# A graph attention layer on one core: the last head as two products of 66 columns, and one comparison in every fourth step on GpSimd

**Trace summary.** One profiled execution on the slowest core, in us unless ns is written; L12 is line 12 of the kernel. 1 busy time (PEld: TensorE's weight loads), 2 busy tenths in 40 slices (PEclk: granted clock), 3 DMA queues, 4 the chain that ended last, 5 costly groups with the idle time before them and its releaser, 6 DMA issues. The chain is left out here.

```text
span 1635.8 us, 55666 instructions
## 1 busy us (share of the span) xinstructions
PE 1565.0 (96%) x25159; PEld 1491.3 (91%) x25159; DVE 1544.3 (94%) x2068; ACT 1498.6 (92%) x1540; POOL 104.9 (6%) x81
## 2 busy tenths in 40 slices
PE   5789999999999999999999999999999999999995
PEld 5778888999999999999999999999999999999995
DVE  6699999999989999999989999999999998999996
ACT  5499999999999999999999999999999998999992
POOL 4000000011000110010100110010100101001101
PEclk9989999999999999999999999999999999999998
DMA  6869799999999999989999889989998989998860
GB/s 185 218 157 222 185 248 223 226 227 246 235 259 241 229 227 268 260 221 211 268 256 239 214 244 271 246 204 248 238 255 233 251 209 267 249 240 216 220 153 15
DMA packets 371248, 369.01 MB, mean 226 GB/s; under 512 B 275904, under 2 KB 301376, under 8 KB 371008
## 3 DMA queue, kind: packets, MB, share of 16 engines
q1 hardware_dynamic: 369968, 364.89, 87.8%
q10 hardware_dynamic: 1040, 0.52, 0.1%
HBM read 293.80 MB, written 4.46 MB: 182 GB/s over the span
## 5 line engine op out<-in xcount | busy, mean ns | idle before, releaser
L1024 PE MATMUL psum<-weights,maskB 128*128 128x132 f16 (+1 forms) x16384 | 1498.8, 219 | 0.0
L1024 PEld LDWEIGHTS psum<-weights,maskB 128*128 128x128 fp8e4 x16384 | 1274.9, 96 | 68.5
L1020 PE MATMUL psum<-weights,edge_cols 128*128 128x264 f16 x4096 | 1118.9, 273 | 20.1 <-DVE maskB L765 20.0
L1025 PE MATMUL psum<-weights,maskB 128*128 128x33 f16 x4096 | 739.0, 180 | 0.0
L903 ACT ACTIVATE below<-hbig,steep 128x1024 fp8e4<-128x1024 f32 x672 | 706.0, 1140 | 32.9 <-DVE maskB L765 31.8
L903 ACT ACTIVATE below<-s_first,steep 128x1024 fp8e4<-128x1024 f32 x672 | 706.5, 1140 | 30.1 <-DVE maskB L765 28.6
L765 DVE TENSOR_TENSOR maskB<-below,edge_cols 128x2048 uint16<-128x2048 uint16 x512 | 623.6, 1218 | 52.7 <-issue 16.9
L1020 PEld LDWEIGHTS psum<-weights,edge_cols 128*128 128x128 fp8e4 x4096 | 399.9, 98 | 22.9 <-issue 15.5
L1025 PEld LDWEIGHTS psum<-weights,maskB 128*128 128x128 fp8e4 x4096 | 397.6, 97 | 0.0
L582 DVE TENSOR_SCALAR region<-region 128x2048 uint8<-128x2048 f32 x256 | 313.5, 1225 | 0.0
L751 DVE TENSOR_SCALAR below<-s_first,negd 128x1024 uint8<-128x1024 f32 x352 | 254.1, 745 | 3.7 <-DMA s_first<-sd_scratch 3.7
(11 more groups left out here) (95 smaller groups left out, 330.4 us busy)
## 6 DMA issues: line engine op xcount, KB each, us to landing
region<-in_adj_dram SPq DMA_DIRECT2D x256, 1024.0 KB, 8.3
s_first<-sd_scratch SPq DMA_DIRECT2D x16, 512.0 KB, 6.7
hbig<-sd_scratch SPq DMA_DIRECT2D x16, 512.0 KB, 6.5
edge_cols<-region SPq DMA_TRANSPOSE x256, 8.2
x_res<-in_x_dram SPq DMA_DIRECT2D x8, 512.0 KB, 7.4
out_dram<-x_res SPq DMA_DIRECT2D x16, 256.0 KB, 6.6
weights<-in_x_dram SPq DMA_DIRECT2D x7, 512.0 KB, 7.1
weights<-in_x_dram ACTq DMA_DIRECT2D x1, 512.0 KB, 4.2
```

Source lines behind the costliest of these rows:

```text
L1020: nc.tensor.matmul(acc_u[it][:, ::2], edge_cols[:, group % 2, j, cols], weights_all[:, k, ::2], start=False, stop=False, skip_group_check= ...
L1024: nc.tensor.matmul(acc[it][:, h::H], mB, w[:, h:4 * H - 1:H], start=False, stop=False, skip_group_check=True)
L1025: last = nc.tensor.matmul(acc[it][:, 2 * H - 1], mB, w[:, 4 * H - 1], start=False, stop=False, skip_group_check=True)
```

**Starting point.**

- median of 3 runs (lowest to highest): 1642.09 us (1637.92 to 1643.47)
- the profiled execution's own time: 1637.46 us
- its span in the trace: 1635.8 us
- busy: TensorE, VectorE, ScalarE, GpSimd: 1565.0, 1544.3, 1498.6, 104.9 us
- mean of one comparison: ScalarE, VectorE: 1140 ns, 745 ns
- granted TensorE clock: 0.992 of full speed

**Reference program.**

```python
h = jnp.maximum(_layernorm(x, axis=-1), 0.0)
h = (h @ W).reshape(n, heads, head_dim)
src = jnp.einsum('nhd,d->nh', h, a[:head_dim, 0])
dst = jnp.einsum('nhd,d->nh', h, a[head_dim:, 0])
e = src[:, :, None] + dst.T[None, :, :]
e = jnp.where(e > 0, e, ALPHA * e)
e = jnp.where(adj[:, None, :] > 0, e, NEG_INF)
attn = jax.nn.softmax(e, axis=-1)
out = jnp.einsum('nhm,mhd->nhd', attn, h).reshape(n, heads * head_dim)
out = (out - mu) / jnp.sqrt(var + LN_EPS) * gamma + beta
return x + out
```

**Modification.** The last head's four column groups (99 and 33 columns before) go as two products of 66. From step 5 on, in the steps with t % 4 == 1, GpSimd makes the comparison of head 1. VectorE makes 10 comparisons in eight steps instead of 11, ScalarE 20 instead of 21, GpSimd 2. GpSimd's reciprocal roots move into the same loop, behind the comparisons.

```diff
--- before.py
+++ after.py
@@ -78,6 +78,7 @@
     PLUS, MINUS = float(0x38), float(0xB8)
     HI = 4
     FLUSH_K = 3
+    POOL_FROM = 5
     FIRST_G = 2
     GIB = 4
     GBLOCKS = NT // GIB
@@ -288,6 +289,7 @@
         edges_turned = [sem(f"edges_turned{i}") for i in range(NROW)]
         signs_made = sem("signs_made")
         below_made = sem("below_made")
+        pool_signs_made = sem("pool_signs_made")
         steep_made = sem("steep_made")
         masks_made = sem("masks_made")
         masks_used = sem("masks_used")
@@ -333,13 +335,17 @@
             eng.wait_ge(flag_made, 1)
             return eng.value_load(flag[0:1, 0:1], min_val=0, max_val=1)
 
+        def pool_signs(t):
+
+            return [1] if t % 4 == 1 and t >= POOL_FROM else []
+
         def dve_signs(t):
 
-            return [0] if t % 2 == 0 or t % 8 == 7 else [0, 1]
+            return [0, 1] if t % 4 == 3 or t % 4 == 1 and t < POOL_FROM else [0]
 
         def act_signs(t):
 
-            return [h for h in range(H) if h not in dve_signs(t)]
+            return [h for h in range(H) if h not in dve_signs(t) + pool_signs(t)]
 
         def over(ap, n):
             return ap.unsqueeze(len(ap.shape)).broadcast_to(list(ap.shape) + [n])
@@ -533,13 +539,34 @@
             takes = fast(pool)
             with pool.If(takes > 0):
 
-                for b in range(BLOCKS):
-                    for q in range(2):
-                        buf = rows_last if b == BLOCKS - 1 and q == 1 else rows_buf
-                        pool.wait_ge(rows_step[q], b * 9 + 7)
-                        nc.gpsimd.tensor_tensor(buf["var"], buf["mv"][:, :, 1], epsc[:, 0:HB], ALU.add).then_inc(var_made, 1)
-                        pool.wait_ge(var_made, b * 2 + q + 1)
-                        nc.gpsimd.tensor_tensor(buf["rstd"], buf["var"], mhalf[:, 0:HB], ALU.pow).then_inc(rows_step[q], 1)
+                def signs(t):
+
+                    b, k = divmod(t, NT)
+                    if k < 4:
+                        pool.wait_ge(rows_loaded[b % 2], 16 * H * (b // 2 + 1))
+                    if t >= DEEP:
+                        pool.wait_ge(masks_made, t - DEEP + 1)
+                    for h in pool_signs(t):
+                        nc.gpsimd.tensor_scalar(below8[:, t % DEEP, h], s_rows[b % 2][:, h], negd[:, k:k + 1, h], PLUS,
+                                                ALU.is_lt, ALU.mult).then_inc(pool_signs_made, 1)
+
+                def row_rstd(b, q):
+
+                    buf = rows_last if b == BLOCKS - 1 and q == 1 else rows_buf
+                    pool.wait_ge(rows_step[q], b * 9 + 7)
+                    nc.gpsimd.tensor_tensor(buf["var"], buf["mv"][:, :, 1], epsc[:, 0:HB], ALU.add).then_inc(var_made, 1)
+                    pool.wait_ge(var_made, b * 2 + q + 1)
+                    nc.gpsimd.tensor_tensor(buf["rstd"], buf["var"], mhalf[:, 0:HB], ALU.pow).then_inc(rows_step[q], 1)
+
+                pool.wait_ge(steep_made, 1)
+                for t in range(STEPS):
+                    b, k = divmod(t, NT)
+                    if pool_signs(t):
+                        signs(t)
+                    if b > 0 and k in (18, 38):
+                        row_rstd(b - 1, (k - 18) // 20)
+                for q in range(2):
+                    row_rstd(BLOCKS - 1, q)
             with pool.Else():
                 with pool.Fori(0, GBLOCKS) as b:
 
@@ -762,6 +789,8 @@
                         dve.wait_ge(masks_used, t - NMASK + 1)
                     dve.wait_ge(signs_made, t + 1)
                     dve.wait_ge(below_made, t + 1)
+                    if pool_signs(t):
+                        dve.wait_ge(pool_signs_made, sum(len(pool_signs(k)) for k in range(t + 1)))
                     nc.vector.tensor_tensor(maskB16[:, t % NMASK], below16[:, t % DEEP],
                                             cols16[:, group % 2, j].unsqueeze(1).broadcast_to([P, H, BI // 2]),
                                             ALU.bitwise_and).then_inc(masks_made, 1)
@@ -1019,10 +1048,14 @@
                                                  skip_group_check=True)
                         nc.tensor.matmul(acc_u[it][:, ::2], edge_cols[:, group % 2, j, cols], weights_all[:, k, ::2], start=False, stop=False,
                                          skip_group_check=True)
-                        for h in range(H):
-                            mB = maskB[:, t % NMASK, h, cols]
-                            nc.tensor.matmul(acc[it][:, h::H], mB, w[:, h:4 * H - 1:H], start=False, stop=False, skip_group_check=True)
-                        last = nc.tensor.matmul(acc[it][:, 2 * H - 1], mB, w[:, 4 * H - 1], start=False, stop=False, skip_group_check=True)
+                        for h in range(H - 1):
+                            nc.tensor.matmul(acc[it][:, h::H], maskB[:, t % NMASK, h, cols], w[:, h::H], start=False, stop=False,
+                                             skip_group_check=True)
+                        mB = maskB[:, t % NMASK, H - 1, cols]
+                        nc.tensor.matmul(acc[it][:, 2 * H - 1::H], mB, w[:, 2 * H - 1:3 * H:H], start=False, stop=False,
+                                         skip_group_check=True)
+                        last = nc.tensor.matmul(acc[it][:, H - 1:2 * H:H], mB, w[:, H - 1::3 * H], start=False, stop=False,
+                                                skip_group_check=True)
                         if k == NT - 1 and it < IB - 1:
                             last.then_inc(tile_done, 1)
                     last.then_inc(masks_used, 1)
```

**Estimate beforehand.** The prediction took TensorE to bound the kernel, with VectorE and ScalarE close behind: 1642 us, less 48 saved on TensorE, plus 12 given back through GpSimd's cost to VectorE, made 1606 us, range 1590 to 1662 us.

**Effect.** The edit cost 4.3% of the run time.

The median is 1712.63 us (1708.52 to 1714.19), against 1642.78 us before in the same comparison: a ratio of 1.0428, with a 95% interval of 1.0409 to 1.0448. The kernel is 70 us slower. The prediction was 1606 us, faster, with a range up to 1662 us.

A forecast was written before the change was run, and what follows sets the result against it.

The forecast's parts named there:

- TensorE set the pace before: From 1200 to 1600 us TensorE is busy 398.48 of 400 us; VectorE and ScalarE about 384 each, trailing by 4%.
- two products of 66 save 0.013 us per tile, 53 us: On TensorE, two products replace 99 and 33 columns at about 0.028 us each; 0.013 us saved over 4096 tiles.
- VectorE and ScalarE would follow: In eight steps of 22.6 us, VectorE sheds 0.66 of about 22.5 us, ScalarE about 1.1 us; both would fit.
- GpSimd's comparison costs VectorE about 0.3 us: Each large comparison on GpSimd was taken to cost VectorE about 0.3 us, making it nearly as slow as TensorE.
- the 12 us that it was to give back: Kernel time lost again, some 12 us, because GpSimd's comparisons make VectorE nearly as slow as TensorE.
- GpSimd's tiny addition: Sign of interference on GpSimd: 0.61 us once, 2.89 us beside busy VectorE work, where VectorE's comparison kept 0.74 us.
- the rest of the sum: TensorE's saving over the kernel: 53 us, leaving about 48 because the first forty steps or so are not TensorE-bound.
- The other side of the prediction: Each GpSimd comparison stops VectorE about 1.1 us; eight steps need 24.0 us, kernel about 1680 us; slower by over 0.3%: 0.26.

**Why the prediction was wrong.**

**What happened.** The main cause of the 70 us is that each of GpSimd's 127 comparisons takes about 1.0 us from VectorE: 0.9 us by longer comparisons there (743 to 927 ns in the mean), 0.1 us by a longer operation of the row normalization (347 to 546 ns). That is 127 us, and VectorE, which had trailed TensorE by 4%, now sets the pace. VectorE gave away 63 comparisons of 0.66 us (from one start, 406.28 us before, to the next, 406.94 us; its recorded length is 0.74), 42 us. Of the net 85 us its idle time ahead of the masks took up 22 (52.7 us before, 31.1 after), which leaves 63 us of the 70 measured. When GpSimd made the same comparisons for nothing, beside the products of 66 and the old sharing, the kernel took 1723 us instead of 1631 and VectorE was busy 129 us longer; when it compared 8 of 1024 columns, 1611 us. GpSimd's late results are a smaller part: masks waited 23.7 us for them between 300 and 1600 us.

**That TensorE set the pace before: right.** It was busy 398.48 of 400 us between 1200 and 1600 us, and a shorter tile alone did make the kernel faster, by 12 us.

**That two products of 66 save 0.013 us per tile, 53 us: the saving was right, a cost behind it was left out.** By the start times in the traces (medians over the tiles), the products of 99 and 33 columns took 46 and 28 ns, and those of 66 take 30 each: 14 ns less. But the product of 264 columns that comes next takes 116 ns instead of 112 in every run with products of 66; why is open. So a tile fell from 0.365 to 0.356 us, 0.0095 us and 39 us over 4096 tiles. The Trainium skill, "TensorE: Matmul & The Clock Gate", section "Wait — 56ns, not 53.3ns?", has start to start never below about 25 ns, and 2.5 ns on top of the columns in longer products. The trace agrees for the short ones: 33 columns took 28 ns, and 66 take 30 against 27.5 for the columns. It differs for the longer ones: products of 132 took 60 ns, 5 above their columns and not 2.5.

**That VectorE and ScalarE would follow: right only with the lighter load.** With the products changed alone the kernel gained 12 us of the 39 (1631.06 us, ratio 0.9922), as TensorE then waited for masks and VectorE for ScalarE's comparisons. With the lighter load of both and almost no data on GpSimd it took 1610.72 us. So relieving them was worth having; GpSimd was the wrong place to send the work.

**That GpSimd's comparison costs VectorE about 0.3 us: the step that failed.** It was 1.0 us. The 0.3 us came from no row, and neither did the 12 us that it was to give back: by the prediction's own figures VectorE would have needed 22.4 us of eight steps, still under TensorE's 22.6. The prediction had seen that GpSimd's tiny addition took 2.89 us once and 0.61 us another time, read the longer one as slowed by busy VectorE work, and saw that VectorE kept its 0.74 us. But the short addition, at 344.29 us before, also ran beside VectorE's comparisons:

```profile
344.12 1.38 DVE L751 TENSOR_SCALAR below<-hbig,negd 128x1024 uint8<-128x1024 f32 x2
```

So these rows do not show what made the other addition long. The comparison that was read as unharmed began 0.13 us before the long addition ended, and GpSimd's operations there move 4 columns each, where its comparison moves 1024. The run with 8 columns on GpSimd points the same way: it left VectorE's comparison at 745 ns. Without that cost the rest of the sum gives 1642 - 48 = 1594 us; with 8 columns the kernel took 1611.

**The other side of the prediction came nearer, in part by luck.** It had each comparison stop VectorE for its whole length, 1.1 us, and gave 1680 us. The direction and the size were nearly right. But the 1.1 us was ScalarE's length; GpSimd's comparison was recorded at 5.9 us in the mean, and VectorE was not stopped for the whole of it. The sum also left out that some waiting remains beside a full VectorE. Between 1200 and 1600 us after, VectorE was still idle 9.4 us of 400.

**Where the two engines meet.** In the timeline after, a comparison of VectorE beside GpSimd's took 1.52 us instead of 0.74, and GpSimd's own recorded spans ran from 4.66 to 7.34 us for the same work, which suggests that GpSimd is held up as well. The Trainium skill, "SBUF — State Buffer", section "Who interferes with whom", says that the two share one pair of ports to SBUF, taken by one instruction at a time while the other blocks, and names `tensor_scalar` among VectorE's instructions that can use this pair beside VectorE's own. The trace agrees in that VectorE's comparisons are held up, by 0.78 us at a time. It differs in the length: VectorE is not held up for the whole span that the profile records for GpSimd, and within that span the masks and the conversion shown kept 1.21 and 1.22 us. The runs show the cost and that it goes with the data; that the ports carry it is the Trainium skill's account and was not isolated by a run.

**What to carry to other kernels.**

Work moved to GpSimd is not free for VectorE: here a 128x1024 comparison on GpSimd cost VectorE 1.0 us, more than the 0.66 us of doing it there. Before moving work, run it beside the kernel into a spare tile that nobody waits for: what that adds to the other engine's busy time is the price (here 129 us for 127 comparisons), and it shows whether waits or contention are to be feared. A small operation that leaves an engine unharmed says little of a large one: 8 columns cost nothing that could be seen, 1024 cost 1.0 us. And when three engines are within 4% of each other, shortening one may give only a part of its sum until the others are relieved too: here 12 us of 39.

**What the runs showed of the hardware that was not expected.**

- The 0.78 us falls on single instructions, and not on all kinds alike. In the trace after, of VectorE's comparisons beside one of GpSimd's, 109 of 185 grew when they came straight behind a mask and 42 of 113 when they came straight behind another comparison. The adjacency conversion, also a `tensor_scalar` from floats to bytes, came straight behind a comparison too, and 124 of 125 beside GpSimd kept their 1.22 us. Why it is spared was not tried.
- GpSimd's comparison of 8 columns takes 3087 ns in the records and of 1024 columns 5863 ns. So its recorded length says little of the data or of what it costs VectorE: about 1.0 us for 1024 columns, and nothing that can be seen for 8.
- A product's start-to-start is its columns at 2.4 per ns and a little more: three products of 132 took 0.18 us, where the columns alone need 0.165.
